# A token scan: where the reciprocal of tanh is computed, and in what order three steps of ScalarE and VectorE are issued

## The chip, the cores and the metric

The kernel runs on one core of one Trainium2 chip. The metric is the device time of one execution in microseconds (us). A core has five engines with a queue each: TensorE (PE in the profile; its weight loads are PEld), VectorE (DVE), ScalarE (ACT), GpSimd (POOL) and SyncE (SP). Each takes its instructions in the order in which they were written; engines meet only at semaphores. PSUM is the accumulator memory, in 8 banks; SBUF is the main on-chip memory.

## The reference, cut to what matters

The program is four layers, each a token mixer and a feed-forward part, on 2048 tokens of width 128 in float32. The part of interest is the fourth layer's mixer (L3_attn), a recurrence in which each token's state h feeds the next token. N is 16, so a token's state is 128 channels (partitions) x 16 complex numbers.

```python
h0 = jnp.broadcast_to(from_polar(jnp.full((N,), 0.01, jnp.float32), phases), (B, D, N, 2))
...
def step(h, inp):
    x_t, dt_t, B_t, C_t, xr_t = inp
    h_carrier = h.mean(axis=1)
    T = jnp.cos((c_phase(xr_t) - c_phase(h_carrier)) / 2.0) ** 2
    alpha = jnp.exp(dt_t[..., None] * A_neg)
    expo = 1.0 + (1.0 - alpha) * KAPPA * (1.0 - T[:, None, :])
    mag, ph = (c_mag(h), c_phase(h))
    cmag = jnp.minimum(jnp.exp(expo * jnp.log(mag + 1e-08)), 10.0)
    h = from_polar(cmag, ph)
    Bx = B_t[:, None, :, :] * (dt_t * x_t)[:, :, None, None]
    h = h + Bx
    h = from_polar(jnp.tanh(c_mag(h)), c_phase(h))
    y_t = jnp.einsum('bnc,bdnc->bd', C_t, h)
    return (h, y_t)
```

## The kernel before

The stages of the four layers follow each other, each closed by a barrier of all engines. `stage_scan` (L1571 on) is the recurrence. It has a short opening block and then one block with a loop over all 2048 tokens, unrolled, on four engines. Tokens go in 64 chunks of SC = 32; r is the token's place in its chunk. Nothing plans the order: each engine's queue is the text of its own function, and every dependence is a semaphore that counts tokens.

One token step s in the kernel's names:

- **TensorE**: `carr` = mean over channels of the state `hist`, two passes of a float32 matmul of 32 columns (L1715), behind an opening matmul that needs no state (L1712). Then 3 filler matmuls of 512 columns (L1719), whose results nobody reads.
- **VectorE**: `v` = state + eps (L1786), its square, its products with the drive (`vm`), `v2` = |v|^2, `dots`, then `pl_aml` = am * ln|h| (L1799), `c2` = the carrier's squared length (L1801), `cdot`, `dots` again, `dot` (L1808), `units` (L1810, needs `rv`), the scan `w` (L1812, the exponent's product as a recurrence over three terms), `un` (L1814, needs `rv`), the cross product in `pairs` (L1816, needs `units`), twice a sum into `pairs` (L1823, needs `mag`), two scans `s_floor`, `s_dir` for the squared lengths after the drive is added (L1825, L1828), `gu`, `g`.
- **VectorE, other work** in the middle of that: the products with C and their sums for finished tokens (r 0 to 7), dt * A of the next chunk (r 8, 9), and from r = 10 on one or two of the next chunk's `drive` instructions (L1643): 32 of them over 22 tokens, so 10 tokens of a chunk have two.
- **VectorE, end of the step**: `den` = (1 + e2s)/2 (L1854), `ug` = g * rg (L1856), `rec` = 1/den (L1858), `hist` = (rec - 1) * ug (L1860). rec - 1 is tanh of the magnitude, since e2s = exp(-2 mag).
- **ScalarE**: from the last token's `rec` comes ln|h| as a chain of four: `t2` (L1728), `lm1`, `lm2`, `lmag` (L1734). Then `csq` = square of the carrier (L1737), `lv` and `rv` = |v|^-1 (L1739, L1741), `lc` and `rc` = |carrier|^-1 (L1743, L1745), `mag` = exp of the scan's result (L1748), `lg`, `lgd`, `smag`, `rg`, `e2s` (L1761 to L1769).

`w_in` counts the three inputs of the scan (`pl_aml`, `dot`, `rc`), `units_in` the two of `units`, `ug_in` the two of `ug`. At a chunk's first token VectorE has two more waits ahead of `v` (L1780s), for the drives and `am`.

Of the kernel before, what the change touches and what calls it, by code (L numbers as in the profile page):

```python
# [10 lines left out]
P = 128  # L11
# [5 lines left out]
ALU = mybir.AluOpType  # L17
ACT = mybir.ActivationFunctionType
# [638 lines left out]
def flat(ap):  # L657
    return ap.rearrange("p a b -> p (a b)")
# [914 lines left out]
SN = 16  # L1573
# [7 lines left out]
def stage_scan(nc, c, dt_sb, dtx, y_out, tab, a_neg):  # L1581
# [7 lines left out]
    with Stage(nc, "scan") as st:  # L1589
# [3 lines left out]
        am = [st.sb(f"am{b}", P, SC, 2, SN) for b in range(2)]  # L1593
        hist = [st.sb(f"hist{b}", P, SC, 2, SN) for b in range(2)]
        prod = st.sb("prod", P, SC, 32)
        rec, t2, den = [st.sb(n, P, SN) for n in "rec t2 den".split()]
        v, vsq, csq, cdot, un, gu, g, ug = [st.sb(n, P, 2, SN) for n in "v vsq csq cdot un gu g ug".split()]
        eps64 = st.sb("eps64", P, 2, 32)
        vm, dots, units = [st.sb(n, P, 2, 2, SN) for n in "vm dots units".split()]
        power = st.sb("power", P, 96)  # L1600
        pairs = st.sb("pairs", P, 2, 64)
        carr = [st.ps(f"carr{b}", P, 512) for b in range(2)]

        to_act, to_act2, in_act, to_dve, to_dve2, to_dve3 = [
            st.ps(n, P, 512) for n in "to_act to_act2 in_act to_dve to_dve2 to_dve3".split()]
# [12 lines left out]
        flat = lambda t: t[:].rearrange("p c n -> p (c n)")  # L1618
# [1 line left out]
        (rows_in, dt_a, alpha, am_made, drive_made, y_prod, y_sum, begun, h_ready, carrier, t2_ready, lm1_ready,  # L1620
         lm2_ready, lmag_ready, lv_ready, csq_ready, lc_ready, w_in, mag_ready, lg_ready, lgd_ready, smag_ready,
         ug_in, e2s_ready, v_ready, vsq_ready, v2_ready, vm_ready, dots_ready, c2_ready, cdot_ready, w_ready,
         units_ready, un_ready, cross_ready, p_ready, s_ready, gu_ready, ug_ready, den_ready, rec_ready, zeroed,
         units_in) = [st.sem(n) for n in (
             "rows_in dt_a alpha am_made drive_made y_prod y_sum begun h_ready carrier t2_ready lm1_ready "
             "lm2_ready lmag_ready lv_ready csq_ready lc_ready w_in mag_ready lg_ready lgd_ready smag_ready ug_in "
             "e2s_ready v_ready vsq_ready v2_ready vm_ready dots_ready c2_ready cdot_ready w_ready units_ready "
             "un_ready cross_ready p_ready s_ready gu_ready ug_ready den_ready rec_ready zeroed units_in").split()]

        def load_rows(sp, t0, b):  # L1630
            sp.dma_start(rows[b][:], tab[t0:t0 + SC, :, :].partition_broadcast(P)).then_inc(rows_in, 16)
# [66 lines left out]
        with nc.Block() as block:  # L1698
# [22 lines left out]
            @block.scalar  # L1721
            def _(act):
                for s in range(T):
                    m, r = divmod(s, SC)

                    if s:
                        act.wait_ge(rec_ready, s)
                    nc.scalar.activation(t2[:], rec[:], ACT.Square, bias=-1.0).then_inc(t2_ready, 1)  # L1728
                    act.wait_ge(t2_ready, s + 1)
                    nc.scalar.activation(lm1, t2[:], ACT.Ln, bias=1e-8).then_inc(lm1_ready, 1)  # L1730
                    act.wait_ge(lm1_ready, s + 1)
                    nc.scalar.activation(lm2, lm1, ACT.Exp, scale=0.5).then_inc(lm2_ready, 1)
# [35 lines left out]
                    act.wait_ge(smag_ready, s + 1)  # L1768
                    nc.scalar.activation(e2s, smag, ACT.Exp, scale=-2.0).then_inc(e2s_ready, 1)  # L1769

            @block.vector
            def _(dve):
                flat4 = lambda t: t[:].rearrange("p k c n -> p (k c) n")
                for s in range(T):
# [60 lines left out]
                    kind, k = divmod(r, 4)  # L1835
# [26 lines left out]

# [287 lines left out]
```

## Time and profile before

| what | us |
|---|---|
| median of 3 runs (lowest, highest) | 10564.21 (10553.69, 10568.5) |
| the profiled execution | 10562.29 |
| span of its instructions | 10560.3 |
| VectorE busy | 8619.8 (82%) |
| TensorE busy | 8427.3 (80%), of it 5780.3 the fillers |
| ScalarE busy | 5292.3 (50%) |
| first `v` to last `v` of the scan | 2548.8 to 10306.2 |

Busy counts the union of an engine's instructions. Instructions of VectorE and ScalarE are pipelined: an instruction may start before the one ahead of it has ended, and one that needs the result of the one ahead starts only after its end. So inside the scan the start times say more than the busy shares, and most of what looks like busy time is a chain of short instructions that wait for each other. Times inside a step are given to 0.01 us, by the start column of the timeline.

### The profile page before, as it was taken

What the parts mean: (1) busy time and instruction counts of PE and PEld (TensorE: products, weight loads), DVE (VectorE), ACT (ScalarE), POOL (GpSimd) and SP (SyncE); (2) the same over time, 40 slices, a digit from 0 to 9 for tenths busy, and PEclk for the clock granted to TensorE, in tenths of its full rate; (3) what the DMA queues carried; (4) which work ended last, traced back from release to release, by engine and by line L of the source; (5) the groups of instructions that cost most, each with busy time, mean ns of one, the idle gap of its engine ahead of it and who ended that gap; (6) DMA issues with size and microseconds to landing.
All of it is one profiled execution on the core that took longest, in us unless ns stands there. A gap on an engine that the chain in (4) does not pass through costs nothing. (4 is left out here: it accounts for less than half of the span.)

```text
span 10560.3 us, 147885 instructions
## 1 busy us (share of the span) xinstructions
PE 8427.3 (80%) x27422; PEld 4571.6 (43%) x27422; DVE 8619.8 (82%) x54498; ACT 5292.3 (50%) x32214; POOL 0.2 (0%) x4
## 2 busy tenths in 40 slices
PE   6888576735888888888888888888888888888887
PEld 5753333322444444444444444444444444444442
DVE  4543444467999999999999999999999999999994
ACT  2222233312555565555655555655555655556551
POOL 0000000000000000000000000000000000000000
PEclk7778688867999999999999999999999999999998
DMA  0000000000000000000000000000000000000000
GB/s 24 0 16 1 5 6 9 6 2 22 17 17 25 17 17 17 17 23 19 17 17 17 17 25 17 17 17 17 17 25 17 17 17 17 25 17 17 17 9 11
DMA packets 22048, 164.94 MB, mean 16 GB/s; under 512 B 5742, under 2 KB 10134, under 8 KB 12246
## 3 DMA queue, kind: packets, MB, share of 16 engines
q1 hardware_dynamic: 17803, 152.03, 3.7%
q14 instruction: 669, 5.48, 0.2%
q10 hardware_dynamic: 3403, 4.59, 0.1%
q8 instruction: 173, 2.83, 0.1%
HBM read 154.50 MB, written 2.11 MB: 15 GB/s over the span
## 5 line engine op out<-in xcount | busy, mean ns | idle before, releaser
L1719 PE MATMUL scan_carr<-top_constants 128*128 128x512 f32 x12288 | 5780.3, 606 | 0.0
L1719 PEld LDWEIGHTS scan_carr<-top_constants 128*128 128x128 f32 x12288 | 2180.3, 191 | 1958.8 <-issue 1958.8
L1715 PE MATMUL scan_carr<-scan_hist,top_constants 128*128 128x32 f32 x4096 | 837.3, 287 | 1190.3 <-DVE scan_hist L1860 1190.3
L1712 PEld LDWEIGHTS scan_carr<-top_constants 128*128 128x128 f32 x4096 | 778.9, 190 | 1048.8 <-issue 1048.8
L1715 PEld LDWEIGHTS scan_carr<-scan_hist,top_constants 128*128 128x128 f32 x4096 | 609.4, 188 | 1417.6 <-DVE scan_hist L1860 1417.6
L1728 ACT ACTIVATE scan_t<-scan_rec 128x16 f32<-128x16 f32 x2048 | 442.2, 216 | 1175.2 <-DVE scan_rec L1858 1161.5
L1761 ACT ACTIVATE scan_in_act<-scan_to_act 128x16 f32<-128x16 f32 x2048 | 344.1, 168 | 953.5 <-DVE scan_to_act L1825 953.5
L1823 DVE TENSOR_TENSOR scan_pairs<-scan_to_dve,scan_units 128x32 f32<-128x32 f32 x4096 | 591.8, 186 | 126.8
L1748 ACT ACTIVATE scan_to_dve<-scan_to_act 128x16 f32<-128x16 f32 x2048 | 344.1, 168 | 680.2 <-DVE scan_to_act L1812 680.2
L1712 PE MATMUL scan_carr<-top_constants 128*128 128x32 f32 x4096 | 623.9, 234 | 69.9 <-PEq L54 69.9
L1812 DVE TENSOR_TENSOR_SCAN scan_to_act<-scan_power 128x48 f32<-128x48 f32 x2048 | 546.0, 267 | 23.9
L1858 DVE RECIPROCAL scan_rec<-scan_den 128x16 f32<-128x16 f32 x2048 | 517.9, 253 | 0.0
L1643 DVE SCALAR_TENSOR_TENSOR scan_drive<-scan_rows,l3a_dtx,scan_eps 128x64 f32<-128x64 f32 x2048 | 515.6, 278 | 0.3 <-DMA scan_rows<-recurrence_rows 0.3
L1825 DVE TENSOR_TENSOR_SCAN scan_to_act<-scan_pairs 128x32 f32<-128x32 f32 x2048 | 475.5, 232 | 0.0
L1786 DVE TENSOR_TENSOR scan_v<-scan_hist,top_constants 128x32 f32<-128x32 f32 x2048 | 397.9, 194 | 79.3 <-PEq L54 3.4
L1832 DVE TENSOR_TENSOR scan_g<-scan_gu,scan_drive 128x32 f32<-128x32 f32 x2048 | 394.6, 193 | 71.9
L1810 DVE TENSOR_TENSOR scan_units<-scan_dots,scan_to_dve 128x64 f32<-128x64 f32 x2048 | 451.8, 221 | 0.0
L1860 DVE SCALAR_TENSOR_TENSOR scan_hist<-scan_rec,scan_ug 128x32 f32<-128x32 f32 x2048 | 392.3, 192 | 70.7
L1789 DVE TENSOR_TENSOR scan_vsq<-scan_v 128x32 f32<-128x32 f32 x2048 | 392.8, 192 | 69.9
L1790 DVE TENSOR_TENSOR scan_vm<-scan_v,scan_drive 128x64 f32<-128x64 f32 x2048 | 447.9, 219 | 0.0
L1745 ACT ACTIVATE scan_power<-scan_in_act 128x16 f32<-128x16 f32 x2048 | 394.0, 192 | 65.5
L1828 DVE TENSOR_TENSOR_SCAN scan_to_act<-scan_pairs 128x32 f32<-128x32 f32 x2048 | 422.2, 206 | 0.0
(635 smaller groups left out, 13947.0 us busy)
## 6 DMA issues: line engine op xcount, KB each, us to landing
scan_rows<-recurrence_rows SPq DMA_DIRECT2D x64, 2048.0 KB, 7.1
l2a_packed<-in_L_attn SPq DMA_DIRECT2D x8, 774.5 KB, 4.3
top_constants<-in_constants SPq DMA_DIRECT2D x1, 2239.0 KB, 10.9
l0f_w<-in_L_ffn_W SPq DMA_DIRECT2D x1, 2048.0 KB
l0f_w<-in_L_ffn_W ACTq DMA_DIRECT2D x1, 2048.0 KB
mod_w<-in_L_wmod SPq DMA_DIRECT2D x4, 384.0 KB, 4.7
l0a_w_in<-in_L_attn_W_in SPq DMA_DIRECT2D x1, 1160.0 KB, 5.4
top_x<-in_x ACTq DMA_DIRECT2D x1, 1024.0 KB, 10.1
```

Source lines behind the costliest of these rows:

```text
L1643: return nc.vector.scalar_tensor_tensor(out=drive[b][:, r].rearrange("p k n -> p (k n)"), in0=rows[b][:, r, 1:3].rearrange("p k n -> p (k ...
L1712: nc.tensor.matmul(carr[s % 2][:, 0:32], c.mean, c.eps32, start=True, stop=False)
L1715: nc.tensor.matmul(carr[s % 2][:, 0:32], c.mean, hist[b][:, r].rearrange("p c n -> p (c n)"), start=False, stop=True).then_inc(carrier, 1)
L1719: nc.tensor.matmul(carr[(s + 1) % 2][:], c.mean, c.square, start=True, stop=True)
L1728: nc.scalar.activation(t2[:], rec[:], ACT.Square, bias=-1.0).then_inc(t2_ready, 1)
L1790: nc.vector.tensor_tensor(vm[:].rearrange("p k c n -> p k (c n)"), over(flat(v), 2), drive[b][:, r], ALU.mult).then_inc(vm_ready, 1)
L1810: nc.vector.tensor_tensor(flat4(units), flat4(dots), over(rv, 4), ALU.mult).then_inc(units_ready, 1)
L1812: nc.vector.tensor_tensor_scan(w, factor, summand, 0.0, ALU.mult, ALU.add).then_inc(w_ready, 1)
L1823: nc.vector.tensor_tensor(twice, over(mag, 2), over(units[:, k, 0], 2), ALU.add).then_inc(p_ready, 1)
L1825: nc.vector.tensor_tensor_scan(s_floor, pairs[:, 0, 0:32], pairs[:, 0, 32:64], 0.0, ALU.mult, ALU.add).then_inc(s_ready, 1)
L1828: nc.vector.tensor_tensor_scan(s_dir, pairs[:, 1, 0:32], pairs[:, 1, 32:64], 0.0, ALU.mult, ALU.add).then_inc(s_ready, 1)
L1858: nc.vector.reciprocal(rec[:], den[:]).then_inc(rec_ready, 1)
```

## The change

Four things change in the token loop. `den` and the reciprocal leave VectorE; in their place ScalarE computes ln(0.5 e2s + 0.5) into `lden` and exp(-lden) into `rec`. On ScalarE, `csq` is issued ahead of `lmag`, and `lc` ahead of `rv`. On VectorE, `c2` is issued ahead of `pl_aml`, and `units` behind the scan `w`. `e2s` and `lden` lie in the bank of ScalarE's other intermediates. One semaphore, `rec_and_ug`, counts both `rec` and `ug`; `t2` and `hist` wait for both of them.

```diff
-        rv, e2s = to_dve3[:, 0:SN], to_dve3[:, SN:2 * SN]
+        rv = to_dve3[:, 0:SN]
...
...
                     if s:
-                        act.wait_ge(rec_ready, s)
+                        act.wait_ge(rec_and_ug, 2 * s)
                     nc.scalar.activation(t2[:], rec[:], ACT.Square, bias=-1.0).then_inc(t2_ready, 1)
...
+                    act.wait_ge(carrier, s + 1)
+                    nc.scalar.activation(flat(csq), carr[s % 2][:, 0:32], ACT.Square).then_inc(csq_ready, 1)
                     act.wait_ge(lm2_ready, s + 1)
                     nc.scalar.activation(lmag, lm2, ACT.Ln, bias=1e-8).then_inc(lmag_ready, 1)
-
-                    act.wait_ge(carrier, s + 1)
-                    nc.scalar.activation(flat(csq), carr[s % 2][:, 0:32], ACT.Square).then_inc(csq_ready, 1)
...
+                    act.wait_ge(c2_ready, s + 1)
+                    nc.scalar.activation(lc, c2, ACT.Ln).then_inc(lc_ready, 1)
                     act.wait_ge(lv_ready, s + 1)
                     nc.scalar.activation(rv, lv, ACT.Exp, scale=-0.5).then_inc(units_in, 1)
...
                     nc.scalar.activation(e2s, smag, ACT.Exp, scale=-2.0).then_inc(e2s_ready, 1)
+                    act.wait_ge(e2s_ready, s + 1)
+                    nc.scalar.activation(lden, e2s, ACT.Ln, scale=0.5, bias=0.5).then_inc(den_ready, 1)
+                    act.wait_ge(den_ready, s + 1)
+                    nc.scalar.activation(rec[:], lden, ACT.Exp, scale=-1.0).then_inc(rec_and_ug, 1)
...
+                    dve.wait_ge(csq_ready, s + 1)
+                    nc.vector.tensor_tensor(c2, csq[:, 0], csq[:, 1], ALU.add).then_inc(c2_ready, 1)
                     dve.wait_ge(lmag_ready, s + 1)
                     nc.vector.tensor_tensor(pl_aml, am[b][:, r], over(lmag, 2), ALU.mult).then_inc(w_in, 1)
...
+                    dve.wait_ge(w_in, 3 * s + 3)
+                    nc.vector.tensor_tensor_scan(w, factor, summand, 0.0, ALU.mult, ALU.add).then_inc(w_ready, 1)
+
                     dve.wait_ge(units_in, 2 * s + 2)
                     nc.vector.tensor_tensor(flat4(units), flat4(dots), over(rv, 4), ALU.mult).then_inc(units_ready, 1)
...
-                    dve.wait_ge(e2s_ready, s + 1)
-                    nc.vector.tensor_scalar(den[:], e2s, 0.5, 0.5, ALU.mult, ALU.add).then_inc(den_ready, 1)
                     dve.wait_ge(ug_in, 2 * s + 2)
-                    nc.vector.tensor_tensor(ug[:], g[:], over(rg, 2), ALU.mult).then_inc(ug_ready, 1)
-                    dve.wait_ge(den_ready, s + 1)
-                    nc.vector.reciprocal(rec[:], den[:]).then_inc(rec_ready, 1)
-                    dve.wait_ge(rec_ready, s + 1)
+                    nc.vector.tensor_tensor(ug[:], g[:], over(rg, 2), ALU.mult).then_inc(rec_and_ug, 1)
+                    dve.wait_ge(rec_and_ug, 2 * s + 2)
                     nc.vector.scalar_tensor_tensor(out=hist[b][:, r], in0=over(rec[:], 2), scalar=-1.0, in1=ug[:],
```

ScalarE's queue before, from `rg` of one token to `rc` of the next. The rows are, in order, `rg`, `e2s`, `t2`, `lm1`, `lm2`, `lmag`, `csq`, `lv`, `rv`, `lc`, `rc`.

```order
L1767 ACTIVATE scan_to_dve2<-scan_in_act 128x16
L1769 ACTIVATE scan_to_dve3<-scan_in_act 128x16
L1728 ACTIVATE scan_t2<-scan_rec 128x16
L1730 ACTIVATE scan_in_act<-scan_t2 128x16
L1732 ACTIVATE scan_in_act<-scan_in_act 128x16
L1734 ACTIVATE scan_to_dve2<-scan_in_act 128x16
L1737 ACTIVATE scan_csq<-scan_carr1 128x32
L1739 ACTIVATE scan_in_act<-scan_to_act2 128x16
L1741 ACTIVATE scan_to_dve3<-scan_in_act 128x16
L1743 ACTIVATE scan_in_act<-scan_to_act 128x16
L1745 ACTIVATE scan_power<-scan_in_act 128x16
```

The same place of ScalarE's queue now: `rg`, `e2s`, `lden`, `rec`, `t2`, `lm1`, `lm2`, `csq`, `lmag`, `lv`, `lc`, `rv`.

```order
L1765 ACTIVATE scan_to_dve2<-scan_in_act 128x16
L1767 ACTIVATE scan_in_act<-scan_in_act 128x16
L1769 ACTIVATE scan_in_act<-scan_in_act 128x16
L1771 ACTIVATE scan_rec<-scan_in_act 128x16
L1727 ACTIVATE scan_t2<-scan_rec 128x16
L1729 ACTIVATE scan_in_act<-scan_t2 128x16
L1731 ACTIVATE scan_in_act<-scan_in_act 128x16
L1733 ACTIVATE scan_csq<-scan_carr0 128x32
L1735 ACTIVATE scan_to_dve2<-scan_in_act 128x16
L1737 ACTIVATE scan_in_act<-scan_to_act2 128x16
L1739 ACTIVATE scan_in_act<-scan_to_act 128x16
L1741 ACTIVATE scan_to_dve3<-scan_in_act 128x16
```

Two activations stand between `e2s` and the next token's `t2`; `csq` has passed `lmag`, and `lc` has passed `rv`.

VectorE's queue before, from `dots` to the second sums into `pairs`:

```order
L1795 TENSOR_TENSOR scan_dots<-scan_vm 128x32
L1799 TENSOR_TENSOR scan_power<-scan_am1,scan_to_dve2 128x2x16
L1801 TENSOR_TENSOR scan_to_act<-scan_csq 128x16
L1802 TENSOR_TENSOR scan_cdot<-scan_carr0,scan_rows1 128x32
L1805 SCALAR_TENSOR_TENSOR scan_dots<-scan_v,scan_dots 128x32
L1808 TENSOR_TENSOR scan_power<-scan_cdot 128x16
L1810 TENSOR_TENSOR scan_units<-scan_dots,scan_to_dve3 128x64
L1812 SCALAR_TENSOR_TENSOR scan_to_act<-scan_power 128x48
L1814 TENSOR_TENSOR scan_un<-scan_v,scan_to_dve3 128x32
L1816 TENSOR_TENSOR scan_pairs<-scan_units 128x2x16
L1823 TENSOR_TENSOR scan_pairs<-scan_to_dve,scan_units 128x2x16 x2
```

The same place now:

```order
L1797 TENSOR_TENSOR scan_dots<-scan_vm 128x32
L1801 TENSOR_TENSOR scan_to_act<-scan_csq 128x16
L1803 TENSOR_TENSOR scan_power<-scan_am1,scan_to_dve2 128x2x16
L1804 TENSOR_TENSOR scan_cdot<-scan_carr1,scan_rows1 128x32
L1807 SCALAR_TENSOR_TENSOR scan_dots<-scan_v,scan_dots 128x32
L1810 TENSOR_TENSOR scan_power<-scan_cdot 128x16
L1812 SCALAR_TENSOR_TENSOR scan_to_act<-scan_power 128x48
L1815 TENSOR_TENSOR scan_units<-scan_dots,scan_to_dve3 128x64
L1816 TENSOR_TENSOR scan_un<-scan_v,scan_to_dve3 128x32
L1818 TENSOR_TENSOR scan_pairs<-scan_units 128x2x16
L1825 TENSOR_TENSOR scan_pairs<-scan_to_dve,scan_units 128x2x16 x2
```

`c2` and `pl_aml` have changed places, and so have `units` and the scan `w`; `un` and the cross product still follow.

VectorE's queue at a token's end before, from `g` to the next `v`, a token with two drives:

```order
L1832 TENSOR_TENSOR scan_g<-scan_gu,scan_drive1 128x32
L1643 SCALAR_TENSOR_TENSOR scan_drive0<-scan_rows0,l3a_dtx,scan_eps64 128x64 x2
L1854 TENSOR_SCALAR scan_den<-scan_to_dve3 128x16
L1856 TENSOR_TENSOR scan_ug<-scan_g,scan_to_dve2 128x32
L1858 RECIPROCAL scan_rec<-scan_den 128x16
L1860 SCALAR_TENSOR_TENSOR scan_hist1<-scan_rec,scan_ug 128x32
L1786 TENSOR_TENSOR scan_v<-scan_hist1,top_constants 128x32
```

And now:

```order
L1834 TENSOR_TENSOR scan_g<-scan_gu,scan_drive1 128x32
L1642 SCALAR_TENSOR_TENSOR scan_drive0<-scan_rows0,l3a_dtx,scan_eps64 128x64 x2
L1856 TENSOR_TENSOR scan_ug<-scan_g,scan_to_dve2 128x32
L1858 SCALAR_TENSOR_TENSOR scan_hist1<-scan_rec,scan_ug 128x32
L1788 TENSOR_TENSOR scan_v<-scan_hist1,top_constants 128x32
```

Of the four instructions behind the drives and ahead of the next `v`, two are left, `ug` and `hist`.

## Rows read from the trace of the kernel before

**Rows 1.** Busy time by engine, one 1000 us stretch; the column after POOL is the granted clock

```profile
4600.00:5600.00 1000.00, 846.31 (x2638) 438.56 (x2639) 942.25 (x6680) 597.02 (x4008) 0.00 (x0) 1.00 0.05 19
```

**Rows 2.** Line 1786, first instruction of a token step; count, durations in ns, first and last start

```profile
L1786 DVE TENSOR_TENSOR scan_v<-scan_hist,top_constants x2048: 192/194/195, 2548.8 to 10306.2; 128x32 f32<-128x32 f32 x187
```

**Rows 3.** Timeline, TensorE, one token step; columns: start, length, engine, line, operation, tiles, count, idle

```profile
5013.52 0.41 PE L1715 MATMUL scan_carr<-scan_hist,top_constants 128*128 128x32 f32 x2 [0.58 <-DVE scan_hist L1860]
```

**Rows 4.** Timeline, ScalarE, the same token step

```profile
5013.94 0.17 ACT L1734 ACTIVATE scan_to_dve<-scan_in_act 128x16 f32<-128x16 f32 x1
5014.02 0.19 ACT L1737 ACTIVATE scan_csq<-scan_carr 128x32 f32<-128x32 f32 x1
5014.18 0.17 ACT L1739 ACTIVATE scan_in_act<-scan_to_act 128x16 f32<-128x16 f32 x1
...
5014.51 0.17 ACT L1743 ACTIVATE scan_in_act<-scan_to_act 128x16 f32<-128x16 f32 x1
5014.71 0.19 ACT L1745 ACTIVATE scan_power<-scan_in_act 128x16 f32<-128x16 f32 x1
5015.23 0.17 ACT L1748 ACTIVATE scan_to_dve<-scan_to_act 128x16 f32<-128x16 f32 x1 [0.33 <-DVE scan_to_act L1812]
5015.93 0.17 ACT L1761 ACTIVATE scan_in_act<-scan_to_act 128x16 f32<-128x16 f32 x1 [0.53 <-DVE scan_to_act L1825]
...
5016.12 0.17 ACT L1765 ACTIVATE scan_in_act<-scan_in_act 128x16 f32<-128x16 f32 x1
...
5016.32 0.17 ACT L1769 ACTIVATE scan_to_dve<-scan_in_act 128x16 f32<-128x16 f32 x1
5017.02 0.22 ACT L1728 ACTIVATE scan_t<-scan_rec 128x16 f32<-128x16 f32 x1 [0.53 <-DVE scan_rec L1858]
```

**Rows 5.** Timeline, VectorE, the same token step, to the start of the next one

```profile
5013.50 0.20 DVE L1786 TENSOR_TENSOR scan_v<-scan_hist,top_constants 128x32 f32<-128x32 f32 x1
...
5013.84 0.22 DVE L1790 TENSOR_TENSOR scan_vm<-scan_v,scan_drive 128x64 f32<-128x64 f32 x1
5013.98 0.17 DVE L1793 TENSOR_TENSOR scan_to_act<-scan_vsq 128x16 f32<-128x16 f32 x1
5014.09 0.19 DVE L1795 TENSOR_TENSOR scan_dots<-scan_vm 128x32 f32<-128x32 f32 x1
5014.20 0.19 DVE L1799 TENSOR_TENSOR scan_power<-scan_am,scan_to_dve 128x32 f32<-128x32 f32 x1
5014.30 0.18 DVE L1801 TENSOR_TENSOR scan_to_act<-scan_csq 128x16 f32<-128x16 f32 x1
...
5014.60 0.18 DVE L1808 TENSOR_TENSOR scan_power<-scan_cdot 128x16 f32<-128x16 f32 x1
...
5014.93 0.27 DVE L1812 TENSOR_TENSOR_SCAN scan_to_act<-scan_power 128x48 f32<-128x48 f32 x1
5015.11 0.17 DVE L1814 TENSOR_TENSOR scan_un<-scan_v,scan_to_dve 128x32 f32<-128x32 f32 x1
...
5015.43 0.29 DVE L1823 TENSOR_TENSOR scan_pairs<-scan_to_dve,scan_units 128x32 f32<-128x32 f32 x2
...
5017.02 0.19 DVE L1860 SCALAR_TENSOR_TENSOR scan_hist<-scan_rec,scan_ug 128x32 f32<-128x32 f32 x1
5017.25 0.20 DVE L1786 TENSOR_TENSOR scan_v<-scan_hist,top_constants 128x32 f32<-128x32 f32 x1
```

**Rows 6.** Timeline, VectorE, end of a token step with two drive instructions

```profile
5023.62 0.19 DVE L1832 TENSOR_TENSOR scan_g<-scan_gu,scan_drive 128x32 f32<-128x32 f32 x1
...
5024.12 0.17 DVE L1854 TENSOR_SCALAR scan_den<-scan_to_dve 128x16 f32<-128x16 f32 x1
...
5024.61 0.19 DVE L1860 SCALAR_TENSOR_TENSOR scan_hist<-scan_rec,scan_ug 128x32 f32<-128x32 f32 x1
```

**Rows 7.** Timeline, VectorE, the last token step of a chunk and the next start

```profile
5096.63 0.19 DVE L1860 SCALAR_TENSOR_TENSOR scan_hist<-scan_rec,scan_ug 128x32 f32<-128x32 f32 x1
5096.96 0.19 DVE L1786 TENSOR_TENSOR scan_v<-scan_hist,top_constants 128x32 f32<-128x32 f32 x1
```

More of the change, by code:

```diff
@@ L1595, in stage_scan @@
         prod = st.sb("prod", P, SC, 32)
-        rec, t2, den = [st.sb(n, P, SN) for n in "rec t2 den".split()]
+        rec, t2 = [st.sb(n, P, SN) for n in "rec t2".split()]
         v, vsq, csq, cdot, un, gu, g, ug = [st.sb(n, P, 2, SN) for n in "v vsq csq cdot un gu g ug".split()]
@@ L1607, in stage_scan @@
         v2, s_dir = to_act2[:, 0:SN], to_act2[:, 32:64]
-        lm1, lm2, lv, lc, lg, lgd, smag = (in_act[:, k * SN:(k + 1) * SN] for k in range(7))
+        lm1, lm2, lv, lc, lg, lgd, smag, e2s, lden = (in_act[:, k * SN:(k + 1) * SN] for k in range(9))
         mag = to_dve[:, 0:SN]
         lmag, rg = to_dve2[:, 0:SN], to_dve2[:, SN:2 * SN]
-        rv, e2s = to_dve3[:, 0:SN], to_dve3[:, SN:2 * SN]
+        rv = to_dve3[:, 0:SN]
         summand, factor, wn = power[:, 0:48], power[:, 48:96], w[:, 2:48:3]
@@ L1622, in stage_scan @@
          ug_in, e2s_ready, v_ready, vsq_ready, v2_ready, vm_ready, dots_ready, c2_ready, cdot_ready, w_ready,
-         units_ready, un_ready, cross_ready, p_ready, s_ready, gu_ready, ug_ready, den_ready, rec_ready, zeroed,
-         units_in) = [st.sem(n) for n in (
+         units_ready, un_ready, cross_ready, p_ready, s_ready, gu_ready, den_ready, rec_and_ug, zeroed, units_in) = [st.sem(n) for n in (
              "rows_in dt_a alpha am_made drive_made y_prod y_sum begun h_ready carrier t2_ready lm1_ready "
@@ L1627, in stage_scan @@
              "e2s_ready v_ready vsq_ready v2_ready vm_ready dots_ready c2_ready cdot_ready w_ready units_ready "
-             "un_ready cross_ready p_ready s_ready gu_ready ug_ready den_ready rec_ready zeroed units_in").split()]
+             "un_ready cross_ready p_ready s_ready gu_ready den_ready rec_and_ug zeroed units_in").split()]
         def load_rows(sp, t0, b):
@@ L1732, in _ @@
                     nc.scalar.activation(lm2, lm1, ACT.Exp, scale=0.5).then_inc(lm2_ready, 1)
+                    act.wait_ge(carrier, s + 1)
+                    nc.scalar.activation(flat(csq), carr[s % 2][:, 0:32], ACT.Square).then_inc(csq_ready, 1)
                     act.wait_ge(lm2_ready, s + 1)
                     nc.scalar.activation(lmag, lm2, ACT.Ln, bias=1e-8).then_inc(lmag_ready, 1)
-                    act.wait_ge(carrier, s + 1)
-                    nc.scalar.activation(flat(csq), carr[s % 2][:, 0:32], ACT.Square).then_inc(csq_ready, 1)
                     act.wait_ge(v2_ready, s + 1)
                     nc.scalar.activation(lv, v2, ACT.Ln).then_inc(lv_ready, 1)
+                    act.wait_ge(c2_ready, s + 1)
+                    nc.scalar.activation(lc, c2, ACT.Ln).then_inc(lc_ready, 1)
                     act.wait_ge(lv_ready, s + 1)
                     nc.scalar.activation(rv, lv, ACT.Exp, scale=-0.5).then_inc(units_in, 1)
-                    act.wait_ge(c2_ready, s + 1)
-                    nc.scalar.activation(lc, c2, ACT.Ln).then_inc(lc_ready, 1)
                     act.wait_ge(lc_ready, s + 1)
@@ L1795, in _ @@
                     nc.vector.tensor_tensor(dots[:, 1], vm[:, :, 0], vm[:, :, 1], ALU.add).then_inc(dots_ready, 1)
+                    dve.wait_ge(csq_ready, s + 1)
+                    nc.vector.tensor_tensor(c2, csq[:, 0], csq[:, 1], ALU.add).then_inc(c2_ready, 1)
                     dve.wait_ge(lmag_ready, s + 1)
                     nc.vector.tensor_tensor(pl_aml, am[b][:, r], over(lmag, 2), ALU.mult).then_inc(w_in, 1)
-                    dve.wait_ge(csq_ready, s + 1)
-                    nc.vector.tensor_tensor(c2, csq[:, 0], csq[:, 1], ALU.add).then_inc(c2_ready, 1)
                     nc.vector.tensor_tensor(flat(cdot), carr[s % 2][:, 0:32], rows[b][:, r, 0, :],
@@ L1808, in _ @@
                     nc.vector.tensor_tensor(dot, cdot[:, 0], cdot[:, 1], ALU.add).then_inc(w_in, 1)
+                    dve.wait_ge(w_in, 3 * s + 3)
+                    nc.vector.tensor_tensor_scan(w, factor, summand, 0.0, ALU.mult, ALU.add).then_inc(w_ready, 1)
                     dve.wait_ge(units_in, 2 * s + 2)
                     nc.vector.tensor_tensor(flat4(units), flat4(dots), over(rv, 4), ALU.mult).then_inc(units_ready, 1)
-                    dve.wait_ge(w_in, 3 * s + 3)
-                    nc.vector.tensor_tensor_scan(w, factor, summand, 0.0, ALU.mult, ALU.add).then_inc(w_ready, 1)
                     nc.vector.tensor_tensor(un[:], v[:], over(rv, 2), ALU.mult).then_inc(un_ready, 1)
```

## The prediction

> **What bounds the kernel now.** I read the span first. From the first `v` at 2548.8 us to the last at 10306.2 us [rows 2] run 2047 token steps, 7757.4 us or 3.790 us each, and the scan is over 73% of the 10560.3 us span. Inside it no engine works without pause: in 1000 us TensorE is busy 846, VectorE 942 and ScalarE 597 us, with the granted clock at 1.00, which is the 2.4 GHz level [rows 1]. VectorE's 942 is the union of instructions that overlap, so it doesn't tell whether VectorE is short of time. The step's own timeline tells it. TensorE stood idle 0.58 us before the state's matmul [rows 3]; ScalarE stood idle 0.33 us before `mag`, 0.53 before `lg` and 0.53 before `t2` [rows 4]. So the step is a loop of short instructions across three engines, and the start times say which hand-over ends last. All times below are those of one token step with one drive instruction, which begins at 5013.50 and ends at 5017.25 [rows 5]; I write 13.50 for 5013.50 and so on.
>
> The loop: state, carrier matmul (13.52 to 13.93) [rows 3], `csq` 14.02, `lc` 14.51, `rc` 14.71, `mag` 15.23, `lg` 15.93, `smag` 16.12, `e2s` 16.32 [rows 4]; on VectorE `c2` 14.30, the scan `w` 14.93, the sums into `pairs` 15.43, `hist` 17.02 [rows 5]. `rc` ends at 14.90 and `w` starts at 14.93: `rc` is what `w` waits for, and a hand-over costs 0.03. Chained activations start 0.20 apart (14.51 to 14.71, 16.12 to 16.32), independent ones 0.08 (13.94 to 14.02) [rows 4].
>
> **csq ahead of lmag, c2 ahead of pl_aml, lc ahead of rv.** `csq` starts 0.08 behind `lmag`, the spacing of the queue, while the matmul ended at 13.93. Put first, it can start between 13.96 (matmul's end plus 0.03) and 14.02 (if the carrier really comes as late as it is read now). I take 13.97; it ends at 14.16 and frees `c2` at 14.19. VectorE issues `dots` at 14.09 and the next instruction at 14.20 [rows 5], so `c2` takes `pl_aml`'s place at 14.20 instead of 14.30. With `csq` at 14.02 it would be 14.25. `lmag` slips to about 14.06, ends by 14.23, and `pl_aml` now runs 0.10 later: one swap of two places, and what follows keeps its start, `dot` at 14.60. `lc` followed `c2` by 0.21, so 14.41; `rc` by 0.20, 14.61; `w` followed `rc` by 0.22, so 14.83. `rv` is queued behind `lc`, which is waiting: it starts at 14.49 and ends at 14.66, and only `units` and `un`, now behind `w`, want it. The other inputs of `w` are `pl_aml` and `dot`; `dot` ends at 14.78 and would let `w` go at 14.81. So `w` starts at 14.83, 0.10 earlier, and 0.02 further on `dot` would hold it.
>
> **units behind w.** Before, `units` stood in the time in which VectorE waited for `rc`, and cost nothing. That cover is gone. After `w` the next instruction starts 0.18 later (14.93 to 15.11) [rows 5]: `units` at 15.01. After 64 elements the next starts 0.14 later (13.84 to 13.98): `un` at 15.15. The cross product needs `units` to end: 15.01 + 0.22 + 0.03 = 15.26; the 0.22 is that of `vm`, the same 64 elements [rows 5]. The sums into `pairs` follow it by 0.10 (the spacing from `pl_aml` to `c2`), at 15.36. Their other input, `mag`, starts 0.30 after `w` and feeds them 0.20 later: 14.83 + 0.50 = 15.33. So VectorE is late, not `mag`, and the sums start at 15.36 instead of 15.43. The step keeps 0.07 of the 0.10.
>
> **The reciprocal on ScalarE.** Before, `hist` follows `e2s` by 0.70 (16.32 to 17.02) [rows 4, 5]: `e2s`, `den`, the reciprocal. Now `lden` starts 0.20 after `e2s`, `rec` 0.20 after that, and `hist` 0.22 after `rec`: the hand-over from `rc` to `w` is the same kind of step, an Exp into SBUF that VectorE waits for. That is 0.62, so 0.08 less. `lden` has a bias, but so has `lg`, and what needs `lg` starts 0.19 later (15.93 to 16.12) [rows 4].
> The next `t2` stands right behind `rec` and waits for `rec` and `ug`. It was released together with `hist` before (both 17.02) and is again, so the four activations of ln|h| keep their place. `ug` wants `rg` and `g`, and stands behind the drives; it now takes `den`'s place.
>
> **Where VectorE has more to do.** In a token with two drives `den` starts 0.50 after `g` (23.62 to 24.12) and `hist` 0.99 after it (24.61) [rows 6]. There VectorE is what is late: the light step's `e2s` is 0.19 to 0.20 after `g`, so this one's is at 23.82, but `den` comes at 24.12. With the reciprocal gone, `hist` comes 0.62 after `e2s`, at 24.44. `ug` in `den`'s place starts at 24.12, ends by 24.30 and is hidden by 0.11. So this step loses 0.17 there, the light one 0.08, and both come out at the same length. The same holds for tokens with a product, a sum or dt * A: they are shorter than two drives. If that cover fails anywhere it costs at most what it costs now.
> Only a chunk's first token is longer: `v` follows `hist` by 0.33 there (96.63 to 96.96) [rows 7] instead of 0.23 (17.02 to 17.25) [rows 5]. This 0.10 stays.
>
> **The sum.** The light step is 3.75, less 0.07, less 0.08: 3.60 us. All steps: 2048 x 3.60 + 64 x 0.10 = 7379. Before: 2048 x 3.790 = 7761. That is 382 us less, so 10562.3 - 382 = 10180 us for the profiled execution. The median of the runs, 10564.2, is 2 above it, which is less than what rounding leaves open: two terms to 0.01 us are 20 us each over 2048 steps. TensorE has room: it was idle 0.58 before its matmul, more than the 0.15 to 0.24 that a step loses, so the fillers don't become the bound, and their share of the time rises, which speaks against a lower clock.
>
> The dearer ends: with `csq` at 14.02, `w` starts at 14.88 and the sums at 15.41, the step is 3.65 and the time 10283. For the activations the upper end from rows is 0.33 each: the longest of 16 columns, 0.22 (`t2`) [rows 4], plus the queue's 0.08 and the hand-over's 0.03. Below: if the cross product isn't held and `mag` is last, the step is 3.57, the time 10119.
>
> **A rule on the price of an activation.** `e2s` follows `smag` by 0.20, and `smag` follows the biased `lg` by 0.19 [rows 4]. The Trainium skill, "ScalarE: Activation LUTs", "What ACT_TABLE_LOAD costs", puts about 93 ns on each operand that is a pointer, as a bias may be; its "Rules for kernel authors" budgets some 0.3 us per activation plus 0.83 ns per element. By the first `lden` would make the step 0.09 longer, by the second the two would be 0.31 each and the reciprocal on ScalarE a loss (estimates from that page). The rows with and without bias are alike at 0.17, so neither is in the sum.
>
> **Rivals.**
> A. The middle gives nothing: the carrier's semaphore or VectorE's queue after `w` takes all of it. For it: `units`, `un` and cross are 0.53 of VectorE in a row (14.83 to 15.36), tight against `mag`. Against: it needs 0.07 more. The step is 3.67 and the time 10562 - (7761 - 7522) = 10323 us. The half case, 10283, belongs here too.
> B. The light steps gain nothing at the end, since `lden` costs more than a row shows, by 0.08: 3.68, 10344 us. Against: `smag` behind `lg`. By the skill's pointer term it is about the same.
> C. Slower. The two chained activations cost 0.33 each: `hist` comes 0.26 later than forecast, the step is 3.86, 7911 for all, so 10712 us. It decides from 0.095 above the row's 0.20 each, where the mean step is 3.79 again. For it: VectorE's `den` and reciprocal took only 0.70 in all, and ScalarE's queue already bears 15 instructions a token. Against: the chained pairs `lc` to `rc`, `lg` to `smag` and `smag` to `e2s` at 0.19 to 0.20 [rows 4]. The skill's budget of 0.3 us and the elements is this case a little past the point of no change.
>
> **How the numbers follow.** Forecast 0.78 (10180, own range 10125 to 10240), A 0.11, B 0.05, C 0.04, and 0.02 for less than 10125. The range from 10115 to 10290 takes in the forecast and the half case of A. A measurement of this kernel tells no change up to about 0.2%, 21 us. Faster: forecast, A, B and the last, 0.95; slower: C, 0.04; no change 0.01.
>
> **What would show it.** In the changed profile: token steps of one length, 3.60, but the last of a chunk, whatever VectorE's other work; `c2` 0.11 behind `dots`; `w` 1.33 after `v`; sums into `pairs` 0.10 behind the cross product and 1.86 after `v`; `hist` 0.62 after `e2s` in all; `ug` ended before `rec` does. It would be wrong if `lden` to `rec` were over 0.20, if `csq` still came 0.52 after `v`, or if `w` waited for `dot`.

## The result, and the profile after

The changed kernel takes 10165.96 us (median of 4 runs, 10157.67 to 10169.66) against 10564.99 us for the kernel before (median of 4). The ratio is 0.9623, with a 95% interval of 0.9606 to 0.964: 399 us less. The forecast was 10180, in a range of 10115 to 10290.

Busy times by engine, from the page of the changed kernel:

```profile
PE 8432.2 (83%) x27422; PEld 4572.5 (45%) x27422; DVE 7895.3 (78%) x50402; ACT 5774.6 (57%) x36310; POOL 0.2 (0%) x4
```

VectorE is busy 7895.3 us instead of 8619.8, ScalarE 5774.6 instead of 5292.3. Neither difference is 399 us. The same stretch of 1000 us as [rows 1], and the first instruction of a token step as [rows 2]:

```profile
4600.00:5600.00 1000.00, 892.20 (x2783) 462.11 (x2782) 894.88 (x6486) 694.39 (x4779) 0.00 (x0) 1.00 0.05 20
```

```profile
L1788 DVE TENSOR_TENSOR scan_v<-scan_hist,top_constants x2048: 192/194/195, 2554.4 to 9914.6; 128x32 f32<-128x32 f32 x187
```

The scan's 2047 steps take 9914.6 - 2554.4 = 7360.2 us, 3.596 us each, where they took 7757.4. That is 397 us less, against 399 between the medians. The two profiled executions differ by 393 (10562.29 and 10169.66), since the scan of the changed one began 5.6 us later (2554.4 against 2548.8). That start lies between 2548.8 and 2560.8 in the runs of this document, whatever the edit. The granted clock stayed at 1.00.

One token step with one drive instruction (a light step, as the prediction calls it), the counterpart of [rows 3], [rows 4] and [rows 5]. TensorE:

```profile
4892.90 0.41 PE L1714 MATMUL scan_carr<-scan_hist,top_constants 128*128 128x32 f32 x2 [0.38 <-DVE scan_hist L1858]
```

ScalarE (`csq`, `lmag`, `lc`, `rv`, `rc`, `mag`, then the tail `e2s`, `lden`, `rec`, `t2`):

```profile
4893.35 0.20 ACT L1733 ACTIVATE scan_csq<-scan_carr 128x32 f32<-128x32 f32 x1
4893.44 0.18 ACT L1735 ACTIVATE scan_to_dve<-scan_in_act 128x16 f32<-128x16 f32 x1
...
4893.79 0.17 ACT L1739 ACTIVATE scan_in_act<-scan_to_act 128x16 f32<-128x16 f32 x1
4893.87 0.16 ACT L1741 ACTIVATE scan_to_dve<-scan_in_act 128x16 f32<-128x16 f32 x1
4893.99 0.19 ACT L1743 ACTIVATE scan_power<-scan_in_act 128x16 f32<-128x16 f32 x1
4894.52 0.17 ACT L1746 ACTIVATE scan_to_dve<-scan_to_act 128x16 f32<-128x16 f32 x1 [0.33 <-DVE scan_to_act L1812]
...
4895.63 0.17 ACT L1767 ACTIVATE scan_in_act<-scan_in_act 128x16 f32<-128x16 f32 x1
4895.83 0.17 ACT L1769 ACTIVATE scan_in_act<-scan_in_act 128x16 f32<-128x16 f32 x1
4896.03 0.18 ACT L1771 ACTIVATE scan_rec<-scan_in_act 128x16 f32<-128x16 f32 x1
4896.24 0.21 ACT L1727 ACTIVATE scan_t<-scan_rec 128x16 f32<-128x16 f32 x1
```

VectorE (`v`, `dots`, `c2`, `pl_aml`, the scan `w`, `units`, `un`, cross, the sums into `pairs`, `ug`, `hist`, the next `v`):

```profile
4892.88 0.20 DVE L1788 TENSOR_TENSOR scan_v<-scan_hist,top_constants 128x32 f32<-128x32 f32 x1
...
4893.47 0.19 DVE L1797 TENSOR_TENSOR scan_dots<-scan_vm 128x32 f32<-128x32 f32 x1
4893.58 0.18 DVE L1801 TENSOR_TENSOR scan_to_act<-scan_csq 128x16 f32<-128x16 f32 x1
4893.67 0.19 DVE L1803 TENSOR_TENSOR scan_power<-scan_am,scan_to_dve 128x32 f32<-128x32 f32 x1
...
4894.22 0.27 DVE L1812 TENSOR_TENSOR_SCAN scan_to_act<-scan_power 128x48 f32<-128x48 f32 x1
4894.39 0.21 DVE L1815 TENSOR_TENSOR scan_units<-scan_dots,scan_to_dve 128x64 f32<-128x64 f32 x1
4894.52 0.17 DVE L1816 TENSOR_TENSOR scan_un<-scan_v,scan_to_dve 128x32 f32<-128x32 f32 x1
4894.63 0.19 DVE L1818 TENSOR_TENSOR scan_pairs<-scan_units 128x32 f32<-128x32 f32 x1
4894.74 0.28 DVE L1825 TENSOR_TENSOR scan_pairs<-scan_to_dve,scan_units 128x32 f32<-128x32 f32 x2
...
4895.74 0.19 DVE L1856 TENSOR_TENSOR scan_ug<-scan_g,scan_to_dve 128x32 f32<-128x32 f32 x1
4896.24 0.19 DVE L1858 SCALAR_TENSOR_TENSOR scan_hist<-scan_rec,scan_ug 128x32 f32<-128x32 f32 x1 [0.31 <-ACT scan_rec L1771]
4896.47 0.19 DVE L1788 TENSOR_TENSOR scan_v<-scan_hist,top_constants 128x32 f32<-128x32 f32 x1
```

Measured from `v` at 92.88: `csq` starts 0.47 after it (before: 0.52), at the matmul's end (93.31) plus the hand-over; `c2` 0.70 after it (0.80), `lc` 0.91 (1.01), `w` 1.34 (1.43), the sums into `pairs` 1.86 (1.93), the next `v` 3.59 (3.75). `hist` starts 0.61 after `e2s` (96.24 - 95.63), where it was 0.70. The middle gives 0.07 and the tail 0.09.

And the end of a step with two drives, as [rows 6], and of the last step of a chunk, as [rows 7]:

```profile
4902.61 0.19 DVE L1834 TENSOR_TENSOR scan_g<-scan_gu,scan_drive 128x32 f32<-128x32 f32 x1
...
4903.11 0.18 DVE L1856 TENSOR_TENSOR scan_ug<-scan_g,scan_to_dve 128x32 f32<-128x32 f32 x1
4903.43 0.19 DVE L1858 SCALAR_TENSOR_TENSOR scan_hist<-scan_rec,scan_ug 128x32 f32<-128x32 f32 x1
```

```profile
4971.67 0.19 DVE L1858 SCALAR_TENSOR_TENSOR scan_hist<-scan_rec,scan_ug 128x32 f32<-128x32 f32 x1
4971.99 0.19 DVE L1788 TENSOR_TENSOR scan_v<-scan_hist,top_constants 128x32 f32<-128x32 f32 x1
```

`ug` stands in `den`'s place, 0.50 after `g`, and `hist` follows `g` by 0.82 instead of 0.99. So the steps have become alike. In one chunk of the trace of before, light steps last 3.74 to 3.75, those with two drives 3.83 to 3.85, and those of the first ten tokens, with a product, a sum or dt * A, 3.77 to 3.79; in the changed kernel all of them last 3.59 or 3.60. The extra time of a chunk's first token is as before: `v` follows `hist` by 0.32, within 0.01 of the 0.33 there.

### The profile page after: what moved, and what is told of

It is laid out like the page before. It is cut to its first block and busy times, and to the rows that moved or that the text cites. A ratio compares the mean times of both kernels' runs of the same rounds, so it can differ in the third digit from the quotient of the medians.

```text
span 10167.7 us, 147883 instructions
## 1 busy us (share of the span) xinstructions
PE 8432.2 (83%) x27422; PEld 4572.5 (45%) x27422; DVE 7895.3 (78%) x50402; ACT 5774.6 (57%) x36310; POOL 0.2 (0%) x4
## 5 line engine op out<-in xcount | busy, mean ns | idle before, releaser
L1733 ACT ACTIVATE scan_csq<-scan_carr 128x32 f32<-128x32 f32 x2048 | 405.0, 198 | 120.6 <-PE scan_carr L1714 2.0
L1815 DVE TENSOR_TENSOR scan_units<-scan_dots,scan_to_dve 128x64 f32<-128x64 f32 x2048 | 422.3, 206 | 0.0
L1729 ACT ACTIVATE scan_in_act<-scan_t 128x16 f32<-128x16 f32 x2048 | 383.6, 187 | 64.6
```

## The experiments

All kernels below ran with the kernel before beside them; its medians were 10568.28 us (e1 to e4) and 10570.44 us (e5 to e8).

### e1: only the reciprocal moves

The edit against the changed kernel:

```diff
-                    act.wait_ge(carrier, s + 1)
-                    nc.scalar.activation(flat(csq), carr[s % 2][:, 0:32], ACT.Square).then_inc(csq_ready, 1)
                     act.wait_ge(lm2_ready, s + 1)
                     nc.scalar.activation(lmag, lm2, ACT.Ln, bias=1e-8).then_inc(lmag_ready, 1)
+                    act.wait_ge(carrier, s + 1)
+                    nc.scalar.activation(flat(csq), carr[s % 2][:, 0:32], ACT.Square).then_inc(csq_ready, 1)
...
```

and likewise `rv` ahead of `lc`, `pl_aml` ahead of `c2` and `units` ahead of `w`, as before the change.

> Only the reciprocal moves to ScalarE; the four orders are those of the kernel before. Theory (the step is a chain of hand-overs, and each part of the change shortens its own piece): hist follows e2s by 0.62 us instead of 0.70, light token steps 3.67 us instead of 3.75, those with two drives fall to the same 3.67, so about 10318 us in all. Rival (the gain is that VectorE has less to issue, and light steps have no use for it): light steps stay at 3.75 and only steps with other work fall to that, about 10485 us.

Measured 10323.59 us, ratio 0.9767 (0.9752 to 0.9782). The starts of `v` in a light step and in the step with two drives behind it:

```profile
4942.71 0.19 DVE L1788 TENSOR_TENSOR scan_v<-scan_hist,top_constants 128x32 f32<-128x32 f32 x1
...
4946.37 0.19 DVE L1788 TENSOR_TENSOR scan_v<-scan_hist,top_constants 128x32 f32<-128x32 f32 x1
...
4950.04 0.19 DVE L1788 TENSOR_TENSOR scan_v<-scan_hist,top_constants 128x32 f32<-128x32 f32 x1
```

The light step is 3.66 us (46.37 - 42.71) and the one with two drives 3.67 (50.04 - 46.37). Light steps did gain, by the shorter tail, though VectorE had waited there before. In the light step of [rows 5] `e2s` ended at 16.49, and `den` started right behind that:

```profile
5016.53 0.17 DVE L1854 TENSOR_SCALAR scan_den<-scan_to_dve 128x16 f32<-128x16 f32 x1
```

The rival's 3.75 for light steps is out. 245 us of the gain are the tail's. Not all of that is the shorter chain: 0.08 us in each of 2048 steps is some 164 us. The other 80 or so come from the 20 tokens of a chunk in which VectorE has more to do: with two drives a step went from 3.84 to 3.67, by 0.17 and not 0.08, and what is above 0.08 is the rival's reason, less for VectorE to issue.

### e2: only the four orders change

The kernel before, with the reciprocal on VectorE, and with the orders of the changed kernel:

```diff
+                    dve.wait_ge(w_in, 3 * s + 3)
+                    nc.vector.tensor_tensor_scan(w, factor, summand, 0.0, ALU.mult, ALU.add).then_inc(w_ready, 1)
+
                     dve.wait_ge(units_in, 2 * s + 2)
                     nc.vector.tensor_tensor(flat4(units), flat4(dots), over(rv, 4), ALU.mult).then_inc(units_ready, 1)
-                    dve.wait_ge(w_in, 3 * s + 3)
-                    nc.vector.tensor_tensor_scan(w, factor, summand, 0.0, ALU.mult, ALU.add).then_inc(w_ready, 1)
-
...
```

> Only the four orders change; den and the reciprocal stay on VectorE. Theory: the sums into pairs start 0.07 us earlier in every token step and the end of the step is as before, so light steps 3.68, steps with two drives 3.77 (their excess of 0.095 stays), about 10420 us in all. Rival (units behind the scan takes back what the scan gains): 10564 us. With e1 the two gains should add up to the 399 us of the whole change, about 247 and 145.

Measured 10414.47 us, ratio 0.9853 (0.9838 to 0.9868). The starts of `v` in a light step and in one with two drives:

```profile
4977.72 0.19 DVE L1785 TENSOR_TENSOR scan_v<-scan_hist,top_constants 128x32 f32<-128x32 f32 x1
...
4981.39 0.20 DVE L1785 TENSOR_TENSOR scan_v<-scan_hist,top_constants 128x32 f32<-128x32 f32 x1
...
4985.16 0.19 DVE L1785 TENSOR_TENSOR scan_v<-scan_hist,top_constants 128x32 f32<-128x32 f32 x1
```

The light step is 3.67, the one with two drives 3.77; the rival's 10564 is out. The excess of 0.10 stays as long as `den` and the reciprocal stand behind the drives. The orders alone give 154 us, the tail alone 245: together 399, the whole of the change. Neither part needs the other.

### e3: units back ahead of the scan

```diff
-                    dve.wait_ge(w_in, 3 * s + 3)
-                    nc.vector.tensor_tensor_scan(w, factor, summand, 0.0, ALU.mult, ALU.add).then_inc(w_ready, 1)
-
                     dve.wait_ge(units_in, 2 * s + 2)
                     nc.vector.tensor_tensor(flat4(units), flat4(dots), over(rv, 4), ALU.mult).then_inc(units_ready, 1)
+                    dve.wait_ge(w_in, 3 * s + 3)
+                    nc.vector.tensor_tensor_scan(w, factor, summand, 0.0, ALU.mult, ALU.add).then_inc(w_ready, 1)
+
```

> The changed kernel with units put back ahead of the scan w. Theory: rv is ready 1.17 us after v, so units starts at 1.19 and the scan may follow 0.14 later, at 1.33, just when rc lets it go (1.337); the cross product then no longer holds the sums into pairs, mag does, and they start 0.024 earlier: 3.568 us a step, about 10117 us. Rival (units in the way of the scan costs its full 0.22): the scan starts at 1.41, and the step is 0.05 longer than in the changed kernel, about 10270 us.

Measured 10135.54 us, ratio 0.9593 (0.958 to 0.9606), 30 us under the changed kernel. VectorE in a light step (`v`, `units`, `w`, cross, the sums), and all `v`:

```profile
4886.66 0.19 DVE L1788 TENSOR_TENSOR scan_v<-scan_hist,top_constants 128x32 f32<-128x32 f32 x1
...
4887.86 0.22 DVE L1812 TENSOR_TENSOR scan_units<-scan_dots,scan_to_dve 128x64 f32<-128x64 f32 x1
4888.00 0.26 DVE L1814 TENSOR_TENSOR_SCAN scan_to_act<-scan_power 128x48 f32<-128x48 f32 x1
...
4888.25 0.19 DVE L1818 TENSOR_TENSOR scan_pairs<-scan_units 128x32 f32<-128x32 f32 x1
4888.50 0.29 DVE L1825 TENSOR_TENSOR scan_pairs<-scan_to_dve,scan_units 128x32 f32<-128x32 f32 x2
```

```profile
L1788 DVE TENSOR_TENSOR scan_v<-scan_hist,top_constants x2048: 192/194/195, 2560.8 to 9881.5; 128x32 f32<-128x32 f32 x187
```

`units` starts 1.20 after `v` and the scan 0.14 behind it, at 1.34, the same 1.34 as in the changed kernel (94.22 - 92.88). The cross product, at 1.59 instead of 1.75, no longer holds the sums, which start at 1.84 instead of 1.86. The rival's scan at 1.41 is out. So the move of `units` behind the scan is the one part of the change that costs something: VectorE was idle in front of the scan and had room for it. At 10136 us this kernel is the fastest of all that ran. The mean step is (9881.5 - 2560.8) / 2047 = 3.576 us, 0.019 less than the changed kernel's, not the 0.024 expected; and its scan began 6 us later (2560.8 against 2554.4), as that start moves from run to run.

### e4: VectorE's old work back, on tiles that nobody uses

```diff
+                    nc.vector.tensor_scalar(spare[0][:], a_neg[:], 0.5, 0.5, ALU.mult, ALU.add)
+                    nc.vector.reciprocal(spare[1][:], a_neg[:])
                     dve.wait_ge(ug_in, 2 * s + 2)
                     nc.vector.tensor_tensor(ug[:], g[:], over(rg, 2), ALU.mult).then_inc(rec_and_ug, 1)
```

> The changed kernel with two instructions added on VectorE ahead of ug, of the shape of den and the reciprocal, on tiles that nobody uses. Theory: in light steps they fall into the time in which VectorE waits for rec and cost nothing; in the 10 steps of a chunk with two drives ug is ready 0.16 us too late, which makes 0.05 us a step in the mean, about 10267 us, and steps of 3.59 and 3.75 side by side. Rival (VectorE is the bound and the change won by freeing it): every step grows by their 0.25 us, about 10680 us.

Measured 10239.59 us, ratio 0.9693 (0.9678 to 0.9708). The starts of `v` around a light step and one with two drives, and the end of the latter (the two spare instructions, `ug`, `hist`):

```profile
4916.95 0.19 DVE L1789 TENSOR_TENSOR scan_v<-scan_hist,top_constants 128x32 f32<-128x32 f32 x1
...
4920.55 0.20 DVE L1789 TENSOR_TENSOR scan_v<-scan_hist,top_constants 128x32 f32<-128x32 f32 x1
...
4923.60 0.17 DVE L1856 TENSOR_SCALAR scan_spare<-l3a_a_neg 128x16 f32<-128x16 f32 x1
4923.67 0.25 DVE L1857 RECIPROCAL scan_spare<-l3a_a_neg 128x16 f32<-128x16 f32 x1
4923.84 0.13 DVE L1859 TENSOR_TENSOR scan_ug<-scan_g,scan_to_dve 128x32 f32<-128x32 f32 x1
4924.00 0.19 DVE L1861 SCALAR_TENSOR_TENSOR scan_hist<-scan_rec,scan_ug 128x32 f32<-128x32 f32 x1
4924.23 0.19 DVE L1789 TENSOR_TENSOR scan_v<-scan_hist,top_constants 128x32 f32<-128x32 f32 x1
```

The light step is 3.60, unchanged to 0.01. The two added instructions take 0.24 us of VectorE's queue (23.60 to 23.84 in the rows above; their lengths of 0.17 and 0.25 overlap), and in the light step that costs nothing. The step with two drives is 3.68, longer by 0.09 where 0.16 was expected. A third kind, which the expectation left out, grew as well: the steps of a chunk's first ten tokens last 3.61 to 3.63 in this trace. Per chunk that is 10 x 0.09 + 10 x 0.03 = 1.2 us, or some 77 us in all, of which 74 were measured. So 12 of a chunk's 32 steps have room for this work and 20 do not; freeing VectorE is not what the light steps gained by, but in the other steps it is part of the gain. The rival's 10680 us, for every step, is out.

The 0.16 was too much because `hist` follows `ug` by 0.16 here (23.84 to 24.00), where the row of `ug` in the changed kernel (0.19 at 95.74) and a hand-over of 0.03 had stood for 0.22.

### e5, e6, e7: one order undone at a time

e5 puts `csq` back behind `lmag` on ScalarE, e6 `c2` back behind `pl_aml` on VectorE, e7 `rv` back ahead of `lc` on ScalarE; all else is as in the changed kernel.

```diff
# e5
-                    act.wait_ge(carrier, s + 1)
-                    nc.scalar.activation(flat(csq), carr[s % 2][:, 0:32], ACT.Square).then_inc(csq_ready, 1)
                     act.wait_ge(lm2_ready, s + 1)
                     nc.scalar.activation(lmag, lm2, ACT.Ln, bias=1e-8).then_inc(lmag_ready, 1)
+                    act.wait_ge(carrier, s + 1)
+                    nc.scalar.activation(flat(csq), carr[s % 2][:, 0:32], ACT.Square).then_inc(csq_ready, 1)
# e6
-                    dve.wait_ge(csq_ready, s + 1)
-                    nc.vector.tensor_tensor(c2, csq[:, 0], csq[:, 1], ALU.add).then_inc(c2_ready, 1)
                     dve.wait_ge(lmag_ready, s + 1)
                     nc.vector.tensor_tensor(pl_aml, am[b][:, r], over(lmag, 2), ALU.mult).then_inc(w_in, 1)
+                    dve.wait_ge(csq_ready, s + 1)
+                    nc.vector.tensor_tensor(c2, csq[:, 0], csq[:, 1], ALU.add).then_inc(c2_ready, 1)
# e7
-                    act.wait_ge(c2_ready, s + 1)
-                    nc.scalar.activation(lc, c2, ACT.Ln).then_inc(lc_ready, 1)
                     act.wait_ge(lv_ready, s + 1)
                     nc.scalar.activation(rv, lv, ACT.Exp, scale=-0.5).then_inc(units_in, 1)
+                    act.wait_ge(c2_ready, s + 1)
+                    nc.scalar.activation(lc, c2, ACT.Ln).then_inc(lc_ready, 1)
```

> The changed kernel with csq put back behind lmag on ScalarE, the other orders as changed. Theory: csq starts 0.52 us after v as before the change, not at 0.465 when the matmul's result is there; c2, lc, rc and the scan all follow it, so the scan and all behind it are 0.05 us later, a step is 3.64 us, about 10270 us. Rival (the carrier comes no earlier than it was read, or the scan waits for dot, so csq's place is worth nothing): 10166 us.

> The changed kernel with c2 put back behind pl_aml on VectorE, the other orders as changed. Theory: ScalarE now issues lmag later (0.56 us after v), so pl_aml is held until 0.77 and c2 behind it until 0.87, 0.17 later than in the changed kernel; lc, rc and the scan follow, a step is 3.76 us, about 10510 us: the swap on ScalarE without the one on VectorE would be a loss against none of the two. Rival (only the queue's place counts, 0.10): a step of 3.69, 10365 us.

> The changed kernel with rv put back ahead of lc on ScalarE. Theory: rv starts 0.88 us after v, lc can follow only 0.08 later, at 0.96 instead of 0.91, and the scan and all behind it are 0.05 later: 3.64 us a step, about 10270 us. Rival (lc waits for c2 anyway, the order is free): 10166 us.

Measured: e5 10266.21 us (ratio 0.9711, 0.9695 to 0.9727), e6 10518.93 us (0.9948, 0.9932 to 0.9965), e7 10266.06 us (0.9713, 0.9697 to 0.9729). The one that costs most is e6; VectorE there, from `v` on (`pl_aml`, `c2`, `w`), and ScalarE's `lmag` and `lc`:

```profile
5002.06 0.19 DVE L1788 TENSOR_TENSOR scan_v<-scan_hist,top_constants 128x32 f32<-128x32 f32 x1
...
5002.84 0.20 DVE L1801 TENSOR_TENSOR scan_power<-scan_am,scan_to_dve 128x32 f32<-128x32 f32 x1
5002.94 0.18 DVE L1803 TENSOR_TENSOR scan_to_act<-scan_csq 128x16 f32<-128x16 f32 x1
...
5003.57 0.27 DVE L1812 TENSOR_TENSOR_SCAN scan_to_act<-scan_power 128x48 f32<-128x48 f32 x1
```

```profile
5002.62 0.18 ACT L1735 ACTIVATE scan_to_dve<-scan_in_act 128x16 f32<-128x16 f32 x1
...
5003.15 0.17 ACT L1739 ACTIVATE scan_in_act<-scan_to_act 128x16 f32<-128x16 f32 x1 [0.24 <-DVE scan_to_act L1803]
```

`csq` has pushed `lmag` to 0.56 after `v`, so `pl_aml` waits until 0.78; `c2`, whose input has been ready since `csq`, stands behind it until 0.88, `lc` starts at 1.09 instead of 0.91 and `w` at 1.51 instead of 1.34. That is later than the 1.43 of the kernel before, so half of a pair of swaps makes the scan start later than no swap at all; the kernel is 353 us slower than with both. e5 and e7 cost 100 us each, 0.05 us a step. The rivals that held a place in the queue to be free are out.

### e8: two fillers instead of three

```diff
-FILLERS = 3
+FILLERS = 2
```

> The changed kernel with 2 filler matmuls a token instead of 3 (their results are read by nobody). Theory (TensorE has room and only its clock matters to the carrier): the granted clock stays at 1.00 in the scan and the time at 10166 us. Rival (the third filler holds the clock): the granted clock falls, the carrier's matmul takes longer and a step grows by more than 0.1 us, over 10370 us. Rival 2 (the fillers delay the carrier's matmul): a shorter step, below 10140 us.

Measured 10162.35 us, ratio 0.9613 (0.9597 to 0.9629), the changed kernel's time within what repeats differ by. The stretch of 1000 us again:

```profile
4600.00:5600.00 1000.00, 653.92 (x2228) 356.86 (x2229) 895.89 (x6490) 694.61 (x4784) 0.00 (x0) 1.00 0.05 20
```

TensorE is busy 653.92 us in 1000 instead of 892.20, at a granted clock of 1.00 still. So the third filler neither held up the matmul that matters nor was needed to hold the clock. No run had fewer than two.

## Why the prediction was right, step by step

- **`csq` at the matmul's end, 0.47 after `v`**: as forecast. The row of before showed it 0.08 behind `lmag`, the queue's spacing, and that was the limit. e5 prices the place at 0.05 us a step.
- **`c2` in `pl_aml`'s place, `lc`, `rc` and `w` 0.10 earlier**: `w` came 0.09 earlier (1.34 against 1.43 after `v`). The forecast was 1.33; each hand-over is good to 0.01.
- **`units` behind `w` takes back 0.03**: `un` at 1.64, cross at 1.75, the sums at 1.86 after `v`, forecast 1.86. They start 0.22 after `mag` (94.52 to 94.74), not 0.20: the cross product is what holds them. e3 shows that this cost was not the price of an early scan: the forecast had asked what hides `units` now, and not whether it could have stayed where it was. `rv` ends 1.15 after `v` (93.87 + 0.16), so it fits ahead of the scan. No number of the sum was wrong by it.
- **The tail, 0.62 from `e2s` to `hist`**: measured 0.61, 0.20 from `e2s` to `lden`, 0.20 to `rec`, 0.21 to `hist`. The neighbour from which the last was taken, `rc` to `w`, has 0.23 here. e1 gives 10324 us for the tail alone; the forecast's rival A, the tail alone, had 10323.
- **The price of an activation.** `lden`, with scale and bias, lasts 0.17 as `e2s` does, and `rec` starts 0.20 behind it. Rivals B and C stood on a higher price and are out. The Trainium skill, "ScalarE: Activation LUTs", "What ACT_TABLE_LOAD costs", adds about 93 ns for each scale or bias that is a pointer operand; by that, were the bias of `lden` one, `rec` would have come 0.29 behind it. Where a bias is read from a tile, the trace agrees with the page. Another stage has two activations of one shape, and only the first lists the constants as a second input (kernel before; the last number ahead of the second bar is the mean in ns):

```profile
L426 ACT ACTIVATE ssm_se<-ssm_se,top_constants 128x16 f32<-128x16 f32 x16 | 4.9, 307 | 0.5
...
L424 ACT ACTIVATE ssm_se<-ssm_sa 128x16 f32<-128x16 f32 x16 | 3.4, 216 | 4.7 <-DVE ssm_sa L444 4.7
```

  That is 91 ns more. The first is a Ln and the second an Exp, but in the scan both last 0.17 (`lg` and `smag`, [rows 4]). The row of `lden`, whose bias is the number 0.5, lists no second input and shows no such time; nor does `lg`'s. The budget in the page's "Rules for kernel authors", about 0.3 us and 0.83 ns an element, is stated for a bias that is a pointer. The prediction read it as the price of any activation, and from that came its estimate of a loss; the 0.20 from one chained activation to the next is for activations without a pointer.
- **All steps of one length**: the mean of 3.596 is the light step's 3.59 with a chunk's 0.10 spread over its 32 tokens. e4 shows from the other side that VectorE's cover in the busier steps is thin.
- **The sum**: 382 us forecast, 399 measured. The 14 us between 10180 and 10166 are rounding: the step without a chunk's share is 3.596 - 0.10/32 = 3.593 us where the sum took 3.60, about the size of the gap: 0.007 over 2048 steps is 14 us. Two slips beside the sum changed nothing in it: the chances of the forecast, A, B and the last add up to 0.96 where 0.95 is given for faster, and the 0.70 that rival C counts for `den` and the reciprocal has `e2s` in it.

Two expectations of experiments were off in size: e4 (10267 expected, 10240 measured), by the term of `ug` and by the ten steps left out, and e3 (10117 expected, 10136 measured), of which 0.005 us a step, some 10 us, are in the steps.

## What to carry to other kernels

In a chain of short instructions across engines, write the start times of one period beside each other and ask at each start which one input or which place in a queue it follows by the usual spacing: here 0.20 us for a chained activation, 0.08 for a queue's next, 0.03 for a hand-over. A sum of such differences forecast a gain of 4% to within 14 us. The busy shares (VectorE 94% in the scan) pointed at an engine that could take 0.24 us more in every light step for nothing, and that was late only in the busier ones: ask for each kind of step by itself which engine is late. And an order is not a property of one instruction: `csq` moved without `c2` loses nearly all that the change won, and each instruction that is moved back behind a critical one should first be tried in the idle time ahead of it.

## What the runs showed of the hardware that was not expected

- `ug`, a 128x32 operation with one input in PSUM, takes 0.18 to 0.19 us in the changed kernel (03.11, 95.74), and 0.13 behind a reciprocal that was still running (23.84), with the next dependent instruction 0.16 after its start. Why is open; no run took it apart.
- TensorE at 654 us of 1000 busy kept the granted clock of 1.00, as at 892.
